# Adaptive convolution and feed-forward kernel: the edge network's last scaled output is held in PSUM, and its two parts are made from there

**Profiler page.** How to read it: one execution, slowest core, us unless ns; L and a number is a source line. 1 busy time by engine, 2 the same in 40 slices (tenths; PEclk the granted TensorE clock), 3 DMA queues, 4 the chain that set the end, 5 groups by cost and what they waited for, 6 DMA issues and landing times.

```text
span 180.4 us, 2421 instructions; the slowest of 8 cores (176.5 to 180.4 us)
## 1 busy us (share of the span) xinstructions
PE 169.3 (94%) x914; PEld 135.1 (75%) x914; DVE 78.7 (44%) x192; ACT 51.6 (29%) x91; POOL 73.4 (41%) x78
## 2 busy tenths in 40 slices
PE   7499999996999999999999999999999999999990
PEld 6398558976978888888888888887788899965420
DVE  7667989479340344040312304044063475461351
ACT  6332294002311442235331413110400000426740
POOL 5586860099400645845618082990000000350044
PEclk9958999996999999999999999999999999999998
DMA  5579829920718996353240000000005436470014
GB/s 130 155 223 289 307 70 241 263 102 23 195 9 301 350 257 222 132 174 89 89 130 0 0 0 0 0 4 0 0 0 177 146 118 160 108 205 21 4 58 174
DMA packets 15243, 22.22 MB, mean 123 GB/s; under 512 B 1824, under 2 KB 10656, under 8 KB 14976
## 3 DMA queue, kind: packets, MB, share of 16 engines
q1 hardware_dynamic: 12032, 13.49, 26.4%
q10 hardware_dynamic: 2560, 6.49, 11.0%
q0 software_dynamic: 640, 2.10, 3.5%
HBM read 14.99 MB, written 3.15 MB: 101 GB/s over the span
## 4 chain that ended last, share of the span: by engine, by line
PE 84%; DVE 5%; ACT 4%; DMA 2%; issue 1%; POOLq 1%; POOL 1%; ACTq 0%; SPq 0%; DVEq 0%
PE bank L895 16%; PE bank L897 16%; PE bank L896 16%; PE bank L823 11%; PE bank L637 3%; ACT hid L1219 3%; PE bank L1143 3%; DMA style<-in_style 2%; PE bank L1128 2%; PE bank L543 2%; PE bank L544 2%; PE bank L537 2%; DVE turned L782 1%; PE bank L1000 1%; PE bank L572 1%; PE bank L362 1%
## 5 line engine op out<-in xcount | busy, mean ns | idle before, releaser
L891 POOL TENSOR_TENSOR u_lo<-raw,u_hi 128x1024 fp32r<-128x1024 f32 (+1 forms) x11 | 26.5, 2409 | 48.9 <-ACT d_hi L885 38.1
L897 PE MATMUL bank<-z_hi,u_lo 128*128 128x512 f32 (+1 forms) x84 | 32.7, 390 | 0.0
L896 PE MATMUL bank<-z_lo,u_hi 128*128 128x512 f32 (+1 forms) x84 | 32.7, 389 | 0.0
L895 PE MATMUL bank<-z_hi,u_hi 128*128 128x512 f32 (+1 forms) x84 | 32.7, 389 | 0.0
L1275 DVE TENSOR_TENSOR hid<-hid,bank 128x512 f32<-128x512 f32 (+1 forms) x11 | 7.6, 687 | 57.2 <-PE bank L897 57.2
L823 PE MATMUL bank<-taps,xin 128*126 128x128 f32 (+1 forms) x192 | 24.6, 284 | 0.0
L823 PEld LDWEIGHTS bank<-taps,xin 128*126 128x126 f32 (+1 forms) x192 | 23.8, 200 | 0.6 <-issue 0.3
L987 POOL DMA_INDIRECT picked<-x_columns,pcol_i x4 | 4.0, 1007 | 35.2 <-DMA x_columns<-columns 34.4
L896 PEld LDWEIGHTS bank<-z_lo,u_hi 128*128 128x128 f32 (+1 forms) x84 | 15.6, 185 | 3.6
L897 PEld LDWEIGHTS bank<-z_hi,u_lo 128*128 128x128 f32 (+1 forms) x84 | 15.6, 185 | 3.5
L895 PEld LDWEIGHTS bank<-z_hi,u_hi 128*128 128x128 f32 (+1 forms) x84 | 15.6, 185 | 3.4
(11 more groups left out here) (153 smaller groups left out, 239.0 us busy)
## 6 DMA issues: line engine op xcount, KB each, us to landing
raw<-in_gu ACTq DMA_DIRECT2D x7, 512.0 KB, 5.9
raw<-in_dn ACTq DMA_DIRECT2D x7, 256.0 KB, 6.5
raw<-in_gu SPq DMA_DIRECT2D x3, 512.0 KB, 7.8
taps<-taps SPq DMA_DIRECT2D x8, 192.0 KB, 3.6
taps<-taps SPq DMA_DIRECT2D x4, 288.0 KB, 3.5
xin<-in_xc SPq DMA_DIRECT2D x1, 1024.0 KB, 8.4
res<-in_xr SPq DMA_DIRECT2D x1, 1024.0 KB, 5.1
x_rows<-res SPq DMA_DIRECT2D x4, 256.0 KB, 2.1
```

The lines of the kernel that those rows point to most:

```text
L891: last = G.tensor_tensor(low, src, high.bitcast(F32), ALU.subtract)
L895: MM(dst, a_hi, b_hi, start=first, stop=False)
L896: MM(dst, a_hi, b_lo, start=False, stop=False)
L897: return MM(dst, a_lo, b_hi, start=False, stop=final)
```

**Starting point.**

- median of 3 runs: 181.49 us (181.09 to 182.79)
- profiled execution, its own time: 182.32 us
- span of its slowest core (core 5): 180.4 us
- spans of the other cores: 176.5 to 179.1 us
- mean granted TensorE clock of cores 5, 6: 0.967, 0.980
- the same, from 42 to 47 us: core 5, core 6, all others: 0.66, 0.70, 1.00
- busy on core 5: TensorE, DVE, GpSimd, ScalarE: 169.3, 78.7, 73.4, 51.6 us
- share of TensorE in the chain that ended last: 84%

**Task.**

```python
x = x + ffn0(cond0(x, cond_512))     # gated FFN: silu(x Wg) * (x Wu), then W_down; I = 1376
x = x + ffn1(cond1(x, cond_512))     # 16 heads: permute, up, gelu, down, unpermute
# cond: four convolutions of width 3 over 512 positions, 32 channels,
# with weights modulated and demodulated by the style of each sample
for i, typ in enumerate(('same', 'upsample', 'same', 'downsample')):
    s = style @ mod_w[i].T + mod_b[i]
    weight = SCALE * w[i] * s[:, None, :, None]
    weight = weight * rsqrt(sum(weight * weight, axis=(2, 3)) + EPS)[:, :, None, None]
    out = conv(out, weight, typ) + biases[i][None, :, None]   # blur after up, before down
```

**Change tried.** The product by the style factor is written to a free part of PSUM bank 3 and no longer to SBUF. The full-precision sum in SBUF (`net_full`) is no longer made. The high part is PSUM value plus bias, rounded to fp32r, as before; the low part is one operation, (PSUM value + bias) - high part. Both blocks use this code.

```diff
--- before.py
+++ after.py
@@ -623,9 +623,8 @@
         nx, ny, nv = (segments(net_one, n) for n in (NX, NY, NV))
         n1, nz, nvb = (segments(net_two, n) for n in (N1, NY, NV))
         nz_sum, nvb_sum = (segments(net_sum, n) for n in (NY, NV))
-        net_out = net_sum[:, 0:wide * J].rearrange("p (g j s) -> p g j s", g=SUBS, j=J)
-        net_full = net_one[:, 0:wide * J].rearrange("p (g j s) -> p g j s", g=SUBS, j=J)
         net_bank = bank[3]
+        net_scaled = net_bank[:, wide * J:2 * wide * J].rearrange("p (g j s) -> p g j s", g=SUBS, j=J)
         net_first, net_even, net_third, net_last = (segments(net_bank, n) for n in (N1, NY // 2, NV, J))
         net_odd = segments(net_bank[:, wide * NY // 2:wide * NY], NY // 2)
 
@@ -772,14 +771,13 @@
                 finish(blur(flat(nvb), flat(nvb_sum), v, 0, total - 3))
             if stage == 4:
                 dve.wait_ge(E.net, 5)
-                link(V.tensor_tensor(net_out.rearrange("p g j s -> p g s j"), net_last,
+                own_bias = bias[:, L * LAYERS + 3:L * LAYERS + 4]
+                link(V.tensor_tensor(net_scaled.rearrange("p g j s -> p g s j"), net_last,
                                      tg[:, L, D3, :].unsqueeze(2).unsqueeze(3).to_broadcast([P, SUBS, SEG, J]), ALU.mult))
-                own_bias = bias[:, L * LAYERS + 3:L * LAYERS + 4]
                 dve.wait_ge(turned_cleared, 1)
-                V.tensor_scalar(net_full, net_out, own_bias, None, ALU.add).then_inc(E.parted, 1)
-                V.tensor_scalar(high_part.bitcast(F32R), net_out, own_bias, None, ALU.add).then_inc(E.parted, 1)
-                dve.wait_ge(E.parted, 2)
-                finish(V.tensor_tensor(low_part, net_full, high_part, ALU.subtract))
+                V.tensor_scalar(high_part.bitcast(F32R), net_scaled, own_bias, None, ALU.add).then_inc(E.parted, 1)
+                dve.wait_ge(E.parted, 1)
+                finish(V.scalar_tensor_tensor(low_part, net_scaled, own_bias, high_part, ALU.add, ALU.subtract))
 
         def rows_parts(eng, copy, L, own):
```

**After the run.** The edit saved 1.8% of the run time.

| | before | after |
|---|---|---|
| median time | 181.82 us (10 runs) | 178.74 us (10 runs) |
| ratio to before, 95% interval | | 0.982, 0.979 to 0.985 |
| span of the slowest core in the profiled execution | 180.4 us | 177.1 us |
| spans of all cores | 176.5 to 180.4 us | 174.4 to 177.1 us |

A forecast was written before the change was run, and what follows sets the result against it. In the first block TensorE waits for DVE's edge operations, slow beside GpSimd; without that wait TensorE's own queue binds. 181.49 - 1.92 (wait) - 0.5 (clock) = 179.1 us, range 178.2 to 180.1 us.

The forecast's parts named there:

- The step from slow to fast operations: First block, DVE's operations after the style product: with a PSUM operand about 0.25 us each, turned tile ready near 38.0 us.
- one operation held to the end of GpSimd's: First block: even if one new DVE operation waited for GpSimd, it would be done at about 39.9 us, TensorE arriving at 40.36.
- The wait removed: First block, before TensorE's transposes: TensorE loses its whole idle wait on DVE, 1.92 us and no more.
- TensorE does not wait from there to the tail: Behind the first block's transposes TensorE is busy without a wait until the tail, so the 1.92 us should reach the end.
- The second block gives nothing: Second block: TensorE does not wait for DVE there, so no gain was expected.
- The clock behind the wait: First block, transposes and 24 products behind the wait: low clock costs about 1.7 us on two of eight cores; 0.5 us counted.

**Why the prediction was right, and which of its terms was too small.**

The kernel before took 181.82 us, the changed one 178.74 us, ratio 0.982 (0.979 to 0.985). The prediction was 179.1 us, in a range from 178.2 to 180.1 us.

**The main cause.** In the first block DVE's last three edge operations, which read SBUF alone, ran beside GpSimd's weight work. Each was held until the GpSimd operation under way had ended, 1.2 to 2.3 us where 0.21 to 0.25 us was its own time. On the slowest core of the kernel before they ended at 38.68, 39.89 and 42.22 us, and GpSimd's operations at 38.63, 39.86 and 42.15 us. From that trace (start us, us, engine, line; its first SBUF operation stands at 37.50 us for 1.18 us):

```profile
36.28 2.35 POOL L891 TENSOR_TENSOR u_lo<-raw,u_hi 128x1024 fp32r<-128x1024 f32 x1 [10.78 <-DVE net_two L733]
...
37.24 0.23 DVE L775 TENSOR_TENSOR net_sum<-bank,tg 128x48 f32<-128x48 f32 x1 [1.04 <-PE bank L637]
...
38.59 1.27 POOL L891 TENSOR_TENSOR d_lo<-raw,d_hi 128x512 fp32r<-128x512 f32 x1
38.59 1.30 DVE L780 TENSOR_SCALAR turned<-net_sum,style 128x48 fp32r<-128x48 f32 x1
...
39.93 2.29 DVE L782 TENSOR_TENSOR turned<-net_one,turned 128x48 f32<-128x48 f32 x1
```

TensorE stood idle 1.92 us for the last of them. With DVE's code left as it was and GpSimd started only after these operations, they took 0.25, 0.24 and 0.21 us and the kernel 179.30 us. That shows the contention as the cause. With DVE copies put into the changed kernel that made TensorE wait 1.93 us again, the time was back at that of before (ratio 1.000, 0.997 to 1.003), which shows that TensorE's wait and what follows from it are the whole gain, to within 0.6 us.

**The step from slow to fast operations: right.** The prediction read in the rows that the slow operations end when GpSimd's do, that those with a PSUM operand beside GpSimd were not slowed, and took 0.25 us for each new one. They took 0.27 us, and the product by the style factor, which now writes PSUM, 0.22 us; it read PSUM in the kernel before as well, and took 0.23 us inside a GpSimd operation. The Trainium skill, "SBUF — State Buffer", section "Who interferes with whom", has the rule: VectorE and GpSimd share one pair of SBUF ports; a VectorE operation with two SBUF inputs fully blocks behind a GpSimd operation that reads SBUF and started first, so does one in a mode which takes both of VectorE's port pairs (`tensor_scalar` can enter one), and one with at most one SBUF input and without such a mode does not. The traces agree in each case they have: `tensor_tensor` with both inputs in SBUF held (2.29 us), `tensor_scalar` from SBUF to SBUF held (1.18 and 1.30 us), the same two with an input in PSUM not held (0.22 and 0.26 us). In which mode an operation ran, no trace shows.

**Which part of the change did it: both, each alone.** The prediction noted that even one operation held to the end of GpSimd's would be in time. The runs show how near that is. With one operation less and everything still in SBUF, both remaining ones were held, the tile was ready 0.36 us ahead of TensorE, and the kernel took 178.75 us. With the values in PSUM and no operation less it took 179.17 us. The gain is a matter of a deadline, TensorE's arrival 4.04 us after the last edge product: three held operations miss it by 1.99 us, and anything that meets it wins the same: GpSimd's later start, the fusion and the place in PSUM gave 178.75 to 179.30 us, with intervals that overlap each other and that of the whole change. The PSUM form meets it with 2.2 us to spare, the fused SBUF form with 0.4 us.

**The wait removed: right.** Predicted 1.92 us, by TensorE's own queue then being the bound. The transposes start 1.99 us earlier after the last edge product, on all cores. From the edge rows' products to the second block's transposes the stretches are as long as before to 0.02 us in the mean, so nothing is given back. That TensorE does not wait from there to the tail was right for the slowest core of the trace from before, but not for every core: on two cores of each kernel the second block's first convolution waits for a transfer (0.46 and 0.61 us before, 0.49 and 0.38 us after). The second block gives nothing, as predicted (10.44 and 10.45 us from its first convolution to its transposes): GpSimd is quiet there.

**The clock behind the wait: the right mechanism, sized too small.** The prediction counted 0.5 us for it. In the profile before, two of eight cores ran the stretch behind the wait at a granted clock of 0.66 and 0.70 on average, that is partly at the lower of the two levels, 1.2 GHz, and needed 4.7 us for it in place of 3.06. The prediction let less than a third of that 1.64 us reach the measured time, since another core would then end last. Filling the wait with seven idle products, and changing nothing else, gave 0.85 us (ratio 0.996, 0.993 to 0.999), and the low clock was gone from that stretch on all eight cores. So the wait cost 1.99 + 0.85 = 2.84 us of the measured 3.08 us; the 0.24 us left are within the intervals. The interval of the filled wait alone, 0.3 to 1.3 us, does not exclude the 0.5 us; that the term was too small follows from the whole gain, of which at least 0.7 us (0.985 of 181.82 us, less 1.99) lie beyond the wait's length. The term was too small because the metric is the slowest of eight cores: 1.64 us on any one of them mostly makes it that one, as it did in the profile of before (core 5) and in that of the kernel with the wait put back (core 2, 180.3 us, the only one of its eight with the low clock in that stretch). The other executions say the same. In 17 of 40 executions of the kernel before, and in 5 of 12 with the wait put back, at least one core had a mean granted clock under 0.97, and in 21 of these 22 the slowest core was such a one; in the 47 executions with the wait removed or filled no core was under 0.97.

The Trainium skill, "TensorE: Matmul & The Clock Gate", section "What's actually happening", says that the array's low clock is the default and that activity releases it. The runs agree in direction: with TensorE idle 1.9 us there, 3 of 16 profiled cores ran the next stretch partly at low clock (two before, one with the wait put back), and with that wait removed or filled none of 48. Why those three and not the other thirteen, which waited just as long, no run here shows.

**What to carry to other kernels.**

When the same DVE operation has two very different durations in one profile, put the ends of the long ones beside the ends of GpSimd's operations. If they coincide, as here within 0.1 us, it is probably held, and a run with GpSimd started later tells. Here a PSUM operand or a later start of GpSimd removed the hold, and a fused operation left one held operation less. Price a TensorE wait not only by its length but by the products behind it: here a wait of 1.9 us cost about 2.8, because some cores ran these products at a lower clock and the slowest core of eight decides. Idle products that just fit into the wait are a cheap way to learn which part is which. And where a gain is a deadline met, look at how much room is left: the smallest change that meets it wins as much as the most thorough one.

**What the runs showed of the hardware that was not expected.**

Useless work in TensorE's wait made the kernel faster: 1.83 us of products of zeros, ratio 0.996 (0.993 to 0.999). An fp32 product of 128x128 stands in the trace as two matmuls of 0.12 to 0.13 us each at this point (14 records for 7 products in 1.83 us, 28 for 14 in 3.39 us); the 14 products were twice too long for that reason and made the transposes 1.24 us late. And a DVE operation that is held shows the hold as its own busy time, not as idle: DVE was busy 78.7 us before and 74.0 us after on the slowest cores, though the work taken out, one operation of 0.25 us in each block, is about 0.5 us.
